# A count loop of one-hot tiles: semaphores per place, and passes that begin at a block's own first group

### What does this kernel compute?

```python
src = jax.random.randint(key2, (20000,), 0, 1250)
dst = jnp.minimum((1250 * jax.random.uniform(key3, (20000,)) ** 2.0).astype(jnp.int32), 9999)
_o = jnp.argsort(dst, stable=True)
src, dst = src[_o], dst[_o]
...
def _gcn_conv(x, row, col, W, b, n_nodes):      # row, col: edges and self-loops
    h = x @ W
    deg = jax.ops.segment_sum(jnp.ones(col.shape[0], x.dtype), col, num_segments=n_nodes)
    dis = jnp.where(deg > 0, jax.lax.rsqrt(deg), 0.0)
    msg = h[row] * (dis[row] * dis[col])[:, None]
    return jax.ops.segment_sum(msg, col, num_segments=n_nodes) + b
...
h = jax.nn.relu(_gcn_conv(_layernorm(x), row, col, W1, b1, n))
x = x + _gcn_conv(h, row, col, W2, b2, n)
...
x = x + ffn(_layernorm(x))                      # router, top 2 of 8 experts, silu gate
```

### What was edited?

The two semaphores `hot_made` and `hot_free` become four each, one per place, and each tile of `hot` is waited for and signalled by itself. The loop's bounds are no longer rounded to multiples of four: it starts at the block's own first group, goes on in steps of four groups, and ends at or behind the block's last group. The pass counter is raised once in a pass, and the index of a group is the loop register on a view shifted by `j`. The steps that rounded the bounds fall away on VectorE.

```diff
@@ -33,6 +33,7 @@
 EG = 4
 GE = -(-EDGES // (EG * P))
 ET = EG * GE
+LAST = -(-EDGES // P)
 B = 64
 NB = NP // B
 HOTW = NT * B
@@ -191,7 +192,7 @@
         ends = sb("ends", [P, 2, 2], F32)
         used = sb("used", [P, 2, 3, NB], F32)
         lim = sb("lim", [2 * NB, 1], F32)
-        lim_row = sb("lim_row", [1, 3, NB], F32)
+        lim_row = sb("lim_row", [1, 2, NB], F32)
         degs = sb("degs", [DB, ND], F32)
         eye_b = sb("eye_b", [P, P], BF16)
         zero_b = sb("zero_b", [P, 1], BF16)
@@ -224,7 +225,6 @@
         e8 = sb("e8", [P, 6, EX], F32)
         thr = sb("thr", [P, EX, NT], F32)
         cmp8 = sb("cmp8", [P, EX, NT], F32)
-        rng_g = sb("rng_g", [1, 2, NB], I32)
         rng_i = sb("rng_i", [1, NB, 2], I32)
 
         edges_in = sem("edges_in")
@@ -258,8 +258,8 @@
         xnT_ps = sem("xnT_ps")
         xnT_made = sem("xnT_made")
         h_ps = sem("h_ps")
-        hot_made = sem("hot_made")
-        hot_free = sem("hot_free")
+        hot_made = [sem(f"hot_made{j}") for j in range(EG)]
+        hot_free = [sem(f"hot_free{j}") for j in range(EG)]
         counts_ps = sem("counts_ps")
         ct_made = sem("ct_made")
         diag_made = sem("diag_made")
@@ -298,10 +298,10 @@
 
         def block_bounds(engine, b):
             _, v = nc.values_load_multi_w_load_instructions(
-                rng_i[0:1, b:b + 4, :].rearrange("p b q -> p (b q)"), engines=[engine], min_val=0, max_val=GE,
+                rng_i[0:1, b:b + 4, :].rearrange("p b q -> p (b q)"), engines=[engine], min_val=0, max_val=LAST,
                 bass_reorder=False,
-                skip_runtime_bounds_check_because="the bounds are held to 0 .. GE where they are made")
-            return [(nc.s_assert_within(v[2 * q], 0, GE - 1, skip_runtime_bounds_check_because="under the end"),
+                skip_runtime_bounds_check_because="no edge lies in a group from LAST on")
+            return [(nc.s_assert_within(v[2 * q], 0, LAST - 1, skip_runtime_bounds_check_because="under the end"),
                      v[2 * q + 1]) for q in range(4)]
 
         def all_rows_stored(eng):
@@ -504,7 +504,8 @@
             pe.wait_ge(hhi_made, 2)
             pe.wait_ge(hlo_made, 2)
             pe.wait_ge(pool_made, 18)
-            pe.sem_inc(hot_free, EG // 2)
+            for j in range(EG):
+                pe.sem_inc(hot_free[j], 1)
 
             for b in range(NB):
                 if b % 4 == 0:
@@ -524,18 +525,17 @@
                 pe.matmul(own[:, at_own:at_own + B], eye_b[:, :], eye_b[:, r * B:(r + 1) * B],
                           start=True, stop=False, skip_group_check=True)
                 pe.matmul(other[:, 0:1], eye_b[:, :], zero_b[:, :], start=True, stop=False, skip_group_check=True)
-                with pe.Fori(first, last) as i:
+                with pe.Fori(first, last, EG) as i:
+                    pe.reg_add(n_hot, n_hot, 1)
                     for j in range(EG):
-                        if j % 2 == 0:
-                            pe.reg_add(n_hot, n_hot, 1)
-                            pe.wait_ge(hot_made, n_hot)
-                        of_source = stat_s[:, bass.ds(EG * i + j, 1), :].rearrange("p a n -> p (a n)")
+
+                        pe.wait_ge(hot_made[j], n_hot)
+                        of_source = stat_s[:, j:ET, :][:, bass.ds(i, 1), :].rearrange("p a n -> p (a n)")
                         for o, half in ((left, 0), (right, 1)):
                             mm = pe.matmul(o[:, 0:HOTW // 2], of_source,
                                            hot[:, j, half * HOTW // 2:(half + 1) * HOTW // 2],
                                            start=False, stop=False, skip_group_check=True)
-                        if j % 2 == 1:
-                            mm.then_inc(hot_free, 1)
+                        mm.then_inc(hot_free[j], 1)
                 pe.matmul(left[:, 0:1], eye_b[:, :], zero_b[:, :], start=False, stop=True, skip_group_check=True)
                 pe.matmul(right[:, 0:1], eye_b[:, :], zero_b[:, :], start=False, stop=True,
                           skip_group_check=True).then_inc(counts_ps, 1)
@@ -896,14 +896,10 @@
                 v.wait_ge(limT_ps, 1)
                 v.tensor_scalar(lim_row[:, 0, :], bank(1)[0:1, 0:NB], -1.0, float(ET), ALU.mult, ALU.add)
                 link(v.tensor_scalar(lim_row[:, 1, :], bank(1)[0:1, NB:2 * NB], 1.0, None, ALU.max))
-                link(v.scalar_tensor_tensor(lim_row[:, 2, :], lim_row[:, 1, :], -1.0, lim_row[:, 0, :],
-                                            ALU.add, ALU.min))
-                v.tensor_scalar(rng_g[0:1, 0, :], lim_row[:, 2, :], 0.0, None, ALU.add)
-                link(v.tensor_scalar(rng_g[0:1, 1, :], lim_row[:, 1, :], float(EG - 1), None, ALU.add))
-                v.tensor_scalar(rng_i[0:1, :, 0], rng_g[0:1, 0, :], EG.bit_length() - 1, None,
-                                ALU.arith_shift_right)
-                v.tensor_scalar(rng_i[0:1, :, 1], rng_g[0:1, 1, :], EG.bit_length() - 1, None,
-                                ALU.arith_shift_right).then_inc(ranges_made, 1)
+
+                v.tensor_scalar(rng_i[0:1, :, 1], lim_row[:, 1, :], 0.0, None, ALU.add)
+                v.scalar_tensor_tensor(rng_i[0:1, :, 0], lim_row[:, 1, :], -1.0, lim_row[:, 0, :],
+                                       ALU.add, ALU.min).then_inc(ranges_made, 1)
 
             stats_of(0, 1)
             v.wait_ge(root_made, 1)
@@ -965,16 +961,13 @@
                 if b % 4 == 0:
                     bounds = block_bounds(mybir.EngineType.DVE, b)
                 first, last = bounds[b % 4]
-                with v.Fori(first, last) as i:
+                with v.Fori(first, last, EG) as i:
+                    v.reg_add(n_hot, n_hot, 1)
                     for j in range(EG):
-                        if j % 2 == 0:
-                            v.reg_add(n_hot, n_hot, 1)
-                            v.wait_ge(hot_free, n_hot)
-
-                        f = v.tensor_scalar(hot[:, j, :], iota[:, :], key[:, bass.ds(EG * i + j, 1)],
-                                            float(-HOTW * b), ALU.subtract, ALU.is_equal)
-                        if j % 2 == 1:
-                            f.then_inc(hot_made, 1)
+                        v.wait_ge(hot_free[j], n_hot)
+
+                        v.tensor_scalar(hot[:, j, :], iota[:, :], key[:, j:ET][:, bass.ds(i, 1)],
+                                        float(-HOTW * b), ALU.subtract, ALU.is_equal).then_inc(hot_made[j], 1)
                 if b == 0:
                     lower_h(PE_EARLY - 1)
                 elif b % 2 == 0 and PE_EARLY - 1 + b // 2 < NT:
```

### What does the profiler show before the change?

How to read it: one execution, slowest core, us unless ns; L and a number is a source line. 1 busy time by engine, 2 the same in 40 slices (tenths; PEclk the granted TensorE clock), 3 DMA queues, 4 the chain that set the end, 5 groups by cost and what they waited for, 6 DMA issues and landing times.

```text
span 817.0 us, 11160 instructions
## 1 busy us (share of the span) xinstructions
PE 736.4 (90%) x3651; PEld 558.7 (68%) x3651; DVE 478.3 (59%) x926; ACT 266.8 (33%) x389; POOL 92.3 (11%) x84
## 2 busy tenths in 40 slices
PE   3876887769999998588999999999999999999994
PEld 1532444438898887456888888888888878888883
DVE  6887667752233664876535736737676767345331
ACT  5672111113232011053324424435544444132111
POOL 3000000000000000021211211211221111112111
PEclk9998999998999997559999999999999999999998
DMA  6000001000000811173129247174949471151111
GB/s 224 1 1 0 0 1 51 1 2 1 0 1 21 332 39 49 39 277 108 37 46 367 36 157 257 26 276 148 322 147 339 137 278 26 26 192 31 34 26 26
DMA packets 20585, 83.45 MB, mean 102 GB/s; under 512 B 3074, under 2 KB 3330, under 8 KB 13376
## 3 DMA queue, kind: packets, MB, share of 16 engines
q1 hardware_dynamic: 14832, 69.53, 22.4%
q0 software_dynamic: 5712, 13.37, 8.4%
HBM read 70.69 MB, written 12.20 MB: 101 GB/s over the span
## 4 chain that ended last, share of the span: by engine, by line
PE 53%; DVE 2%; issue 0%; ACT 0%; POOL 0%; DVEq 0%; POOLq 0%; ACTq 0%
PE ps L1335 48%; PE ps L1315 4%; DVE wlo_a L1433 1%; POOL out L1274 0%; DVE a L1448 0%; ACT ysb L1380 0%; DVE xlo L1423 0%; ACT t L1395 0%; DVE t L1439 0%; ACT xhi L1384 0%; DVEq L1233 0%; DVEq L1232 0%; DVEq L1446 0%; DVEq L1438 0%; POOLq L1305 0%
## 5 line engine op out<-in xcount | busy, mean ns | idle before, releaser
L1335 PE MATMUL ps<-whi,xlo 128*128 128x512 f32 x384 | 108.9, 406 | 0.0
L1335 PE MATMUL ps<-whi,xhi 128*128 128x512 f32 x384 | 106.6, 400 | 0.7 <-ACT xhi L1384 0.7
L534 PE MATMUL ps<-hot,stat_s 128*128 128x320 bf16 x472 | 79.1, 308 | 18.8 <-DVE hot L974 18.3
L974 DVE TENSOR_SCALAR hot<-iota,key 128x640 bf16<-128x640 f16 x236 | 75.6, 382 | 34.2 <-PE ps L534 33.5
L1397 ACT ACTIVATE ahi<-ps 128x512 fp32r<-128x512 f32 x48 | 28.7, 598 | 177.2 <-PE ps L1315 177.2
L1335 PEld LDWEIGHTS ps<-whi,xhi 128*128 128x128 f32 x384 | 73.0, 190 | 18.7 <-ACT xhi L1384 1.1
L1335 PEld LDWEIGHTS ps<-whi,xlo 128*128 128x128 f32 x384 | 71.6, 192 | 15.5
L1433 DVE TENSOR_TENSOR wlo_a<-raw,whi 128x2048 fp32r<-128x2048 f32 x33 | 74.4, 2286 | 9.3 <-ACT whi L1389 9.3
L534 PEld LDWEIGHTS ps<-hot,stat_s 128*128 x472 | 38.1, 99 | 54.6 <-issue 43.9
L1335 PE MATMUL ps<-wlo_a,xhi 128*128 128x512 f32 x256 | 71.6, 402 | 0.0
L1439 DVE TENSOR_TENSOR t<-ps,bias 128x512 f32<-128x512 f32 x48 | 33.1, 690 | 64.0 <-PE ps L1335 63.9
(11 more groups left out here) (239 smaller groups left out, 1047.5 us busy)
## 6 DMA issues: line engine op xcount, KB each, us to landing
raw<-in_wall SPq DMA_DIRECT2D x33, 1024.0 KB, 5.9
raw_b<-in_wall SPq DMA_DIRECT2D x15, 1024.0 KB, 5.9
bias<-in_fc1b SPq DMA_DIRECT2D x8, 1024.0 KB, 8.6
xres<-in_x SPq DMA_DIRECT2D x3, 768.0 KB, 6.3
expert_inputs<-xn SPq DMA_DIRECT2D x9, 256.0 KB, 2.0
out<-xres SPq DMA_DIRECT2D x9, 256.0 KB
Wg<-in_W SPq DMA_DIRECT2D x2, 1024.0 KB, 8.0
xg<-expert_inputs,next_i POOLq DMA_INDIRECT x26, 3.4
```

Of the source, the lines that this page charges most:

```text
L534: mm = pe.matmul(o[:, 0:HOTW // 2], of_source, hot[:, j, half * HOTW // 2:(half + 1) * HOTW // 2], start=False, stop=False, skip_group_che ...
L974: f = v.tensor_scalar(hot[:, j, :], iota[:, :], key[:, bass.ds(EG * i + j, 1)], float(-HOTW * b), ALU.subtract, ALU.is_equal)
L1335: mm = pe.matmul(o, l[:, k, :], w(e, c)[:, k, :], start=start and n == 0, stop=stop and n == len(steps) - 1)
```

### How long did it take before?

| | before |
|---|---|
| time, median of 3 runs | 818.94 us (818.32 to 820.21) |
| the profiled execution's own time | 818.97 us |
| its span in the trace | 817.0 us |
| mean granted TensorE clock | 0.954 |
| TensorE matmul busy | 736.4 us (90%) |
| VectorE busy | 478.3 us (59%) |
| ScalarE busy | 266.8 us (33%) |
| count loop, first to last matmul start | 67.0 to 178.0 us |

### What was expected?

The round trip of a pair was taken to bound the count loop's pass: 59 × 1.70 = 100 us becomes 51 × 1.35 = 69 us, 31 us less, of which 4 us are given back; predicted 792 us, range 783 to 803.

### Faster or slower?

The edit saved 3.2% of the run time.

| | before | changed |
|---|---|---|
| time, median | 818.79 us (4 runs, 818.32 to 820.21) | 792.57 us (4 runs, 790.87 to 794.08) |
| ratio | | 0.9681 (95% interval 0.9663 to 0.9699) |
| span of the profiled execution | 817.0 us | 792.1 us |
| tiles made in the count loop | 236 (59 passes) | 208 (52 passes) |
| first to last count product | 67.0 to 178.0 us: 111.0 us | 67.2 to 150.7 us: 83.5 us |

The changed kernel takes 3.2% less time, 26.2 us by the medians. The loop itself became 27.5 us shorter.

A forecast was written before the change was run, and what follows sets the result against it.

The forecast's parts named there:

- the handshake bounds the pass: Count loop: the round trip of a pair of tiles, not either engine's work, sets the pass at 1.70 us.
- The register work: Count loop, rival in the follow-ups: register work for each group, not the semaphores, set the pace; no chance given.
- The engines' own pace: Count loop: about 1.15 us a pass on TensorE, 1.2 us on VectorE; with branch and register work 1.35 us taken.
- The round trip of a single place: Count loop: make 0.38, until TensorE starts 0.12, two matmuls 0.16 + 0.31, back 0.07, about 1.04 us.
- The number of passes: Count loop: begun at each block's own first group, about 51 passes in place of 59; about 14 us of the gain.
- What was given back: Count loop: 4 us of the 31 us gain lost, because block openings and h tiles had hidden under waits.
- the gain reaches the end: Stages behind the count loop: they wait for the last counts and keep TensorE busy, so the gain should reach the end.
- The feared loss: Count loop: wait and signal on every tile break VectorE's overlap, pass 2.0 us, about 822 us; slower given 0.03.

### Why was the prediction right?

**The main cause.** In the kernel before, VectorE and TensorE handed the one-hot tiles over in pairs, and a pass of four groups took 1.70 us, though the tiles need 1.28 us and the products 1.31 us. The round trip of a pair, through both engines and both signals, bounded it: TensorE started 0.83 us behind VectorE, and VectorE 0.87 us behind TensorE. The change shortened the loop in two ways: each place goes round by itself, so that a steady pass falls to about 1.34 us, and the loop has 52 passes in place of 59. The loop fell from 111.0 to 83.5 us and the time from 818.79 to 792.57 us (ratio 0.9681, interval 0.9663 to 0.9699); 792 us had been forecast.

**That the handshake bounds the pass.** Shown on the chip. With the single semaphores alone, the old rounding and the old index kept, the kernel took 801.12 us (819.2 us for the kernel before beside it), and a steady pass 1.33 us. With the pairs kept and only the passes changed, a pass stayed at 1.68 us and TensorE still waited 41 times for a tile, 14.6 us in all. With two single places in place of four, a pass rose to 2.24 us and the time to 836.64 us: the round trip, not the count of signals, sets the pace where it is longer than the engines' work on the places at hand. The register work that the change also touched is no rival: with the old index kept, the pass fell to 1.33 us, and with the new index and the pairs it stayed at 1.68 us. The Trainium skill, Perfetto Trace Analysis, section "DVE / Act Engine Instruction (TENSOR_ADD, Activation, etc)", says that a VectorE record ends when the write is acknowledged and the signal is pushed, and that the signal has still to spread. This case agrees: TensorE starts about 0.15 us behind the end of a tile's 0.38 us (127.46 to 127.99 us in the kernel with two places).

**The engines' own pace, 1.35 us a pass.** Right in size, 1.34 us in the long first block, but with some luck: the 0.15 to 0.2 us that the prediction put on top of the engines' 1.15 to 1.2 us, for branch and register work, rested on no row. TensorE's weight loads show where it is seen: eight loads in 0.93 us and then 0.27 to 0.47 us at the turn of a pass, with no engine named as the cause. The loop's branch falls there: 207 ns at the median on TensorE's sequencer, and 56 ns on VectorE's. The Trainium skill, Advanced Engine Details and Errata, section "Control Flow Timing", gives about 108 ns for a compare-and-branch; the trace differs on both engines, and the measurement decides. How much of the branch runs beside products, and which engine holds the other in the last 0.2 us, stays open.

**The round trip of a single place, 1.04 us.** The term was too small: with two places it measured 1.12 us. The two signals had been put at 0.12 and 0.07 us; they took 0.15 and about 0.14 us. The trace of the kernel before already gives the first: TensorE's 0.83 us behind VectorE, less 0.68 us for two tiles. The forecast doesn't suffer by it, since both values lie under the 1.34 us of four groups.

**The number of passes.** Worked out from the law of the destinations as about 51, traced as 52. With the passes alone changed the time fell by 13.5 us (to 805.67 us), near the 14 us that had been put down for eight passes at 1.70 us. That it came so near is in part luck: seven at 1.70 us are 11.9 us, and 0.7 us of the loop's 13.1 us were gained in the first block, where no pass fell away.

**The two halves don't add up.** 18.1 us and 13.5 us make 31.6 us, and together they gave 26.2 us. The prediction paid for this rightly in its sum, since it took the fewer passes at the old price and the shorter pass over the remaining passes only. Part of the overlap is that a pass that falls away is worth 1.70 us with pairs and 1.34 us with singles, 7 x 0.36 = 2.5 us. Most of the rest lies in the first block, which has nine passes in all four kernels. The traces show its length, from its first product to the next block's, and for how long of it the granted clock still stood at 0.50 (us):

| | loop | first block | of it at 0.50 |
|---|---|---|---|
| before | 111.0 | 18.7 | 5.7 |
| single semaphores alone | 91.9 | 15.1 | 2.8 |
| passes alone | 97.9 | 18.0 | 3.2 |
| both | 83.5 | 16.4 | 5.9 |

The loops alone would add up to 19.1 + 13.1 = 32.2 us, and both together gave 27.5 us, 4.7 us less. In the first block each of the two halves ran fewer passes at the low clock than the kernel before, and the changed kernel did not: that makes 1.3 us between both and the single semaphores alone, and 0.7 us between before and the passes alone, about 2 us together. With the 2.5 us this covers nearly all of the 4.7 us. There is one trace of each kernel, so whether the clock rises at the same place in each execution isn't shown.

**What was given back.** The prediction set 11 us for h tiles and block openings and 4 us for what had been hidden under waits. 83.5 - 52 x 1.34 = 13.8 us are left for both, against 15; the runs don't part the one from the other. One part of it had not been named: the first passes run at a granted clock of 0.50 (1.2 GHz), after TensorE had stood 5.7 us before the loop, and take 2.13 us each in the changed kernel, about 2.2 us more in all than at 1.34 us (an estimate: 5.9 us at that clock hold 2.8 passes, each 0.79 us longer). There TensorE's products bound the loop (busy 3.00 of the 3.00 us from 70 us on), and the finer signals bring little: in the kernel before, a pass took 2.23 us in that stretch, at a granted clock of 0.50 too.

**That the gain reaches the end.** It does: the first aggregation starts 27.0 us earlier and the experts 25.9 us earlier. The span's 24.9 us are 2.4 us less than the 27.3 us by which the loop ends earlier, and no run shows that the change causes this. The profiled execution was the slowest of the four (794.08 us). And from the first to the second aggregation the same code took 78.5 us before, 79.9 us after, and 78.1, 76.9 and 79.2 us with the single semaphores alone, with the passes alone and with two places.

**The feared loss.** A signal on every tile was named as the strongest way to slower, by breaking VectorE's overlap. It did not: two tiles took 0.69 us with a signal each (in the kernel with two places) and 0.68 us with one signal for both (with the pairs kept and the passes changed). By the Trainium skill, VectorE: DVE Perf Modes, section "The DRAIN you can't avoid", a signal behind each of eight operations costs no more than one behind the last; the trace agrees.

### What carries over to other kernels?

When two engines both show gaps of a few tenths of a microsecond and each names the other as the releaser, compare the round trip of a place (make, signal, use, signal back) with the engines' work on all places that are in flight: if it is longer, split the signals or add places, for both engines are then faster than their loop (here the split was tried, and taking places away, but not more than four places). A dose test settles it: fewer places at the same number of signals must slow the loop by the round trip. And loop bounds rounded to a step cost whole passes at each block, which can be counted from the data before anything is run.

### What did the runs show of the hardware?

- A hand-over between VectorE and TensorE cost about 0.15 us each way beyond the recorded work: a place of 0.38 us on VectorE and two overlapped products on TensorE, about 0.45 us, went round in 1.12 us.
- A signal on each VectorE tile cost nothing measurable (0.69 against 0.68 us for two tiles).
- TensorE's granted clock was 0.50 from 67 to 73 us, behind 5.7 us in which it had stood, and a pass of eight products took 2.13 us there and 1.34 us at the full clock (2.4 GHz).
- The branch of a loop with bounds from registers took 207 ns at the median on TensorE's sequencer and 56 ns on VectorE's, once in each pass; one register operation for each group took 46 and 57 ns.
